# Exponentials over three PSUM banks in five of the eight halves of an attention, and a narrower last key tile

**Profile.** How to read it: one execution, slowest core, us unless ns; L and a number is a source line. 1 busy time by engine, 2 the same in 40 slices (tenths; PEclk the granted TensorE clock), 3 DMA queues, 4 the chain that set the end, 5 groups by cost and what they waited for, 6 DMA issues and landing times.

```text
span 3867.2 us, 86196 instructions
## 1 busy us (share of the span) xinstructions
PE 3650.5 (94%) x32286; PEld 1383.1 (36%) x32290; DVE 1791.0 (46%) x1797; ACT 2565.1 (66%) x2720; POOL 490.9 (13%) x1844
## 2 busy tenths in 40 slices
PE   6999999999989999999999999989888899897989
PEld 4333333334433333333333333332222223453444
DVE  3222222224377777777777777643121211343344
ACT  4999999993445555555555555479999999301321
POOL 1222222220000000000000000023222332001200
PEclk8999999999999999999999999999999999998989
DMA  5323232212111111111111110000000000000000
GB/s 174 102 78 105 83 101 82 97 69 65 56 38 39 38 40 40 40 39 38 39 38 39 43 38 1 1 23 4 4 4 4 4 29 2 20 24 1 0 12 28
DMA packets 104943, 162.72 MB, mean 42 GB/s; under 512 B 23108, under 2 KB 46048, under 8 KB 103104
## 3 DMA queue, kind: packets, MB, share of 16 engines
q1 hardware_dynamic: 104640, 158.16, 12.8%
HBM read 93.24 MB, written 64.88 MB: 41 GB/s over the span
## 4 chain that ended last, share of the span: by engine, by line
PE 70%; ACT 12%; issue 11%; DVE 4%; ACTq 1%; SPq 1%; DMA 1%; POOL 0%; DVEq 0%; POOLq 0%
PE ps L840 18%; PE ps L865 18%; ACT probs L1203 12%; PE ps L601 7%; PE ps L587 4%; PE ps L744 3%; PE ps L482 3%; PE ps L723 2%; PE ps L1012 2%; PE ps L1023 2%; PE ps L488 2%; PE ps L1071 2%; PE ps L1085 1%; PE ps L730 1%; PE ps L277 1%
## 5 line engine op out<-in xcount | busy, mean ns | idle before, releaser
L1203 ACT ACTIVATE probs<-ps 128x1024 f32<-128x1024 f32 x1632 | 1514.2, 1068 | 53.6 <-PE ps L587 53.4
L1301 ACT ACTIVATE probs<-ps 128x1024 f32<-128x1024 f32 x808 | 827.8, 1025 | 593.6 <-PE ps L840 579.4
L2093 DVE TENSOR_TENSOR vbuf<-vbuf,probs 128x1024 f32<-128x1024 f32 x784 | 952.8, 1223 | 329.8 <-ACT probs L1301 329.8
L601 PE MATMUL ps<-probs,vst 128*32 128x512 f32 x6528 | 860.5, 599 | 76.8 <-ACT probs L1203 76.3
L587 PE MATMUL ps<-qz,kst 32*128 32x512 f32 x3264 | 414.0, 495 | 22.2 <-issue 13.5
L587 PEld LDWEIGHTS ps<-qz,kst 32*128 32x128 f32 x3264 | 160.6, 182 | 707.8 <-issue 638.6
L1895 DVE COPY qs<-ps 128x512 f32<-128x512 f32 (+1 forms) x208 | 141.7, 681 | 577.9 <-PE ps L482 280.1
L1455 POOL CAST kst<-kb 128x128 fp32r (+1 forms) x816 | 250.5, 307 | 1228.7 <-PE ps L601 1132.5
L840 PE MATMUL ps<-probs,kb 64*64 64x512 f32 x2560 | 332.2, 589 | 0.0
L840 PE MATMUL ps<-probs,qz 64*64 64x512 f32 x2048 | 268.2, 594 | 6.7 <-issue 6.5
L865 PE MATMUL ps<-probs,qz 64*64 64x512 f32 x2048 | 267.3, 592 | 2.6 <-DVE kb L2118 1.8
(11 more groups left out here) (412 smaller groups left out, 3178.0 us busy)
## 6 DMA issues: line engine op xcount, KB each, us to landing
kv_scratch<-qs SPq DMA_DIRECT2D x192, 256.0 KB, 2.0
kb<-kv_scratch SPq DMA_DIRECT2D x72, 256.0 KB, 2.9
qz<-kv_scratch SPq DMA_DIRECT2D x64, 256.0 KB, 2.9
kb<-k_scratch SPq DMA_DIRECT2D x12, 816.0 KB, 7.0
vbuf<-in_L_ffn_W SPq DMA_DIRECT2D x32, 256.0 KB, 3.0
klo<-kv_scratch SPq DMA_DIRECT2D x32, 256.0 KB, 2.9
k_scratch<-klo SPq DMA_DIRECT2D x12, 512.0 KB, 4.1
qs<-kv_scratch SPq DMA_DIRECT2D x24, 256.0 KB, 3.0
```

The costliest lines, as they stand in the source:

```text
L601: mm = pe.matmul(ps[32 * j:32 * j + 32, 6 + half, :], vst[:, r, 32 * j:32 * j + 32], probs[:, r, j * HT:(j + 1) * HT], start=start, stop=stop)
L1203: act.activation(probs[:, r, b * T:(b + 1) * T].rearrange("p (h n) -> p h n", h=2), ps[:, 2 * buf:2 * buf + 2, :], ACT.Exp, scale=HD8 ** - ...
L1301: act.activation(pr1[:, (u + (u == LAST1) + 2 * odd) % 4], ps[:, 2 * b:2 * b + 2, :], ACT.Exp, scale=HD64 ** -0.5)\
L2093: dve.tensor_tensor(sum1[:, odd, h], sum1[:, odd, h], e, ALU.add).then_inc(s["added"], 1)
```

**Starting point.**

| | us |
|---|---|
| measured, median of 3 | 3873.33 (3866.7 to 3875.84) |
| profiled execution | 3869.18, span 3867.2 |
| TensorE busy | 3650.5 (94% of the span) |
| ScalarE busy | 2565.1 (66%) |
| VectorE busy | 1791.0 (46%) |
| GpSimd busy | 490.9 (13%) |
| third attention's exponentials | in the stretch 2540 to 3320 |

**Task.**

```python
def _L2_xattn_ref(query, key, value, Wq, bq, Wk, bk, Wv, bv, Wo, bo):
    ...
    HEAD_DIM = QUERY_DIM // NUM_HEADS            # 128 // 16 = 8
    SCALE = HEAD_DIM ** (-0.5)
    ...
    q = (query @ Wq + bq).reshape(B, Nq, NUM_HEADS, HEAD_DIM).transpose(0, 2, 1, 3)
    k = (key @ Wk + bk).reshape(B, Nk, NUM_HEADS, HEAD_DIM).transpose(0, 2, 1, 3)
    v = (value @ Wv + bv).reshape(B, Nk, NUM_HEADS, HEAD_DIM).transpose(0, 2, 1, 3)
    attn = jnp.einsum('bhqd,bhkd->bhqk', q, k) * SCALE
    attn = jax.nn.softmax(attn, axis=-1)
    out = jnp.einsum('bhqk,bhkd->bhqd', attn, v)
    out = out.transpose(0, 2, 1, 3).reshape(B, Nq, QUERY_DIM)
    return out @ Wo + bo
```

**Patch.** In halves 2, 3, 4, 5 and 7 of the third attention, an exponential covers three banks, 128x1536, and the scores lie in two buffers of three banks; the 201 blocks of a half (50 tiles of four heads and one block for the last tile) make 67 triples. In both attentions the last tile, which has 4 keys, gets one score block instead of four: GpSimd puts its keys on the diagonal blocks of a 128x128 tile, so that the four heads' scores lie in four bands of 32 partitions of one block; one exponential of 128x512 follows, and four value blocks of 32 rows each. In the third attention the key jobs of groups 2 and 3 are spread over both halves of the group before, one job per three tiles, where they were in its second half alone; keys are staged when the scores that used the slot are done, no longer when its values are. The loops of ScalarE go over one half each, and the third attention's staging is unrolled. Its core:

```diff
+TRIPLES = {2: 1, 3: 0, 4: 1, 5: 0, 7: 1}
+TURNED = {CENTRED: 2}
+CHUNKS_IN = {1: range(NC), 2: range(7), 3: range(7, NC), 4: range(7), 5: range(7, NC)}
+LAST3 = (G * SF + 1) // 3 - 1
+
+
+def pairs_after(u):
+    return 2 * ST if u == LAST3 else 3 * (u + 1) // 2
+
...
-                for u in range(m):
+                for u in range(min(m, SF - t0)):
                     mm = pe.matmul(ps[:, 4 + c % 2, u * P:(u + 1) * P], ctxT[:, (t0 + u) * P:(t0 + u + 1) * P],
                                    w8[:, n, 2, :], start=True, stop=True)
+                if t0 + m == ST:
+                    for j in range(G):
+                        mm = pe.matmul(ps[32 * j:32 * j + 32, 4 + c % 2, (m - 1) * P:m * P], ctxT[:, SF * P:SF * P + 32],
+                                       w8[:, n, 2, :], start=True, stop=True)
...
                 def next_keys(gh, c, p0, p1):
 
+                    g = gh // 2 + 1
                     if p0 == 0:
-                        if c == 0:
+                        if c == CHUNKS_IN[gh][0]:
                             pe.wait_ge(s["den_copied"], gh + DENS[layer])
                         else:
-                            pe.wait_ge(s["kv_moved"], KJOBS + (gh // 2 + 1) * NC - 1 + c)
-                    keys_spread(gh // 2 + 1, c, p0, p1, 6)
+                            pe.wait_ge(s["kv_moved"], KJOBS + g * NC - 1 + c)
...
-                def qk(half, t, r):
-                    pe.wait_ge(s["staged"], (t - TILES[layer]) * 2 + STAGED[layer] + 2)
+                def qk(half, t, r, tail=False):
+                    pe.wait_ge(s["staged"], (t - TILES[layer]) * 2 + STAGED[layer] + (2 if n == 0 else 1))
                     pe.wait_ge(s["exp_done"], (t - TILES[layer]) * 2 + UNITS[layer] + 2)
+                    if tail:
+                        pe.matmul(ps[:, 4 * r % (2 * RING), :], kst[:, r, :], qh[:, half, :], start=True, stop=True)\
+                            .then_inc(s["scores_ready"], 2)
+                    else:
+                        for j in range(G):
+                            band = slice(32 * j, 32 * j + 32)
+                            mm = pe.matmul(ps[:, (4 * r + j) % (2 * RING), :], kst[band, r, :], qh[band, half, :],
+                                           start=True, stop=True)
+                            if j % 2:
+                                mm.then_inc(s["scores_ready"], 1)
...
+                bank_free = [0] * (2 * RING)
+
+                def take(banks, done):
+                    pe.wait_ge(s["exp_done"], max(bank_free[b] for b in banks) + UNITS[layer] + RING)
+                    for b in banks:
+                        bank_free[b] = done
...
+                def qk_tail(gh):
+                    bank = (4 * SF + 2 * TURNED.get(gh, 0)) % (2 * RING)
+                    pe.wait_ge(s["staged"], (gh * ST + SF) * 2 + STAGED[layer] + 1)
+                    take((bank,), (gh + 1) * (2 * ST))
+                    pe.matmul(ps[:, bank, :], kst[:, SF % RING, :], qh[:, gh % 2, :], start=True, stop=True)\
+                        .then_inc(s["scores_ready"], 2)
+
+                def qk_triple(gh, u):
+                    bank = (TRIPLES[gh] + u) % 2 * 3
+                    heads = [divmod(3 * u + k, G) for k in range(3)]
+                    pe.wait_ge(s["staged"], (gh * ST + heads[-1][0]) * 2 + STAGED[layer] + 1)
+                    take(range(bank, bank + 3), gh * (2 * ST) + pairs_after(u))
+                    for k, (t, j) in enumerate(heads):
+                        band = slice(32 * j, 32 * j + 32) if t < SF else slice(0, P)
+                        mm = pe.matmul(ps[:, bank + k, :], kst[band, t % RING, :], qh[band, gh % 2, :], start=True, stop=True)
+                    mm.then_inc(s["scores_ready"], pairs_after(u) - pairs_after(u - 1))
 
                 def av(g, half, t, r, start, stop):
                     if start:
@@ -596,10 +649,18 @@
                             pe.wait_ge(s["kv_moved"], (g * 2 + half) * JOBS + 1)
                         elif g * 2 + half == CENTRED + 1:
                             pe.wait_ge(s["cov_copied"], 1)
+                        elif g * 2 + half > 1 and half:
+                            pe.wait_ge(s["kv_moved"], KJOBS + (g + 1) * NC + CHUNKS_IN[g * 2 + half][0] - 1)
+                    if n:
+                        pe.wait_ge(s["staged"], (t - TILES[layer]) * 2 + STAGED[layer] + 2)
                     pe.wait_ge(s["exp_done"], (t - TILES[layer]) * 2 + UNITS[layer] + 2 + RING)
                     for j in range(G):
-                        mm = pe.matmul(ps[32 * j:32 * j + 32, 6 + half, :], vst[:, r, 32 * j:32 * j + 32],
-                                       probs[:, r, j * HT:(j + 1) * HT], start=start, stop=stop)
+                        band = slice(32 * j, 32 * j + 32)
+                        if stop:
+                            mm = pe.matmul(ps[band, 6 + half, :], vst[band, r, band], probs[band, r, 0:HT], start=start, stop=stop)
+                        else:
+                            mm = pe.matmul(ps[band, 6 + half, :], vst[:, r, band], probs[:, r, j * HT:(j + 1) * HT],
+                                           start=start, stop=stop)
                     mm.then_inc(s["av_done"], 1)
...
+                def ring_jobs(gh, i):
+                    if gh in CHUNKS_IN:
+                        k = 2 * CHUNKS_IN[gh][0] + i - 2
+                        if i >= 2 and k // 2 in CHUNKS_IN[gh]:
+                            half_job(next_keys, gh, k)
+                    elif gh == CENTRED + 1:
+                        for k in range(V3_PARTS):
+                            if 2 + k * (ST // RING - 2) // V3_PARTS == i:
+                                half_job(values3, gh, k)
+
+                def values2(gh, t):
+                    jobs2(gh, t)
+                    av(gh // 2, gh % 2, gh * ST + t + TILES[2], t % RING, t == 0, t + 1 == ST)
+                    if t == RING - 1 and gh:
+                        previous_sums(gh)
+
+                def begin2(gh, step):
+                    if gh == 2 * NG:
+                        return
+                    if step == 0:
+                        queries_ready(gh // 2, gh % 2)
+                    if gh in TRIPLES:
+                        qk_triple(gh, step)
+                    elif step < 2:
+                        qk_pair(gh, 0, step)
+                def by_triples(gh):
+                    for i in range(ST // RING):
+                        last = i + 1 == ST // RING
+                        if i or gh - 1 not in TRIPLES:
+                            qk_triple(gh, 4 * i + 2)
+                        ring_jobs(gh, i)
+                        if last:
+                            begin2(gh + 1, 0)
+                        else:
+                            qk_triple(gh, 4 * i + 3)
+                        values2(gh, 3 * i)
+                        if last:
+                            begin2(gh + 1, 1)
+                        else:
+                            qk_triple(gh, 4 * i + 4)
+                        values2(gh, 3 * i + 1)
+                        if last:
+                            begin2(gh + 1, 2)
+                        else:
+                            qk_triple(gh, 4 * i + 5)
+                        values2(gh, 3 * i + 2)
...
+            def exps8_triples(gh, layer):
+
+                flat = probs[:, :, :].rearrange("p r n -> p (r n)")
+
+                def triple(i, v, last=False):
+
+                    bank = (TRIPLES[gh] + v) % 2 * 3
+                    act.wait_ge(s["av_done"], i * RING + (min(v, RING - 1) + gh * ST + TILES[layer] + 1))
+                    act.wait_ge(s["scores_ready"], i * (2 * RING) + (gh * (2 * ST) + UNITS[layer] + (2 * RING if last else pairs_after(v))))
+                    act.activation(flat[:, v * (3 * HT):(v + 1) * (3 * HT)].rearrange("p (h n) -> p h n", h=3), ps[:, bank:bank + 3, :],
+                                   ACT.Exp, scale=HD8 ** -0.5).then_inc(s["exp_done"], 3 if last else pairs_after(v) - pairs_after(v - 1))
+
+                with act.Fori(0, ST // RING - 1) as i:
+                    for v in range(4):
+                        triple(i, v)
+                for v in range(3):
+                    triple(ST // RING - 1, v, v == 2)
+
+            def exps8_loop(layer, ready, base, triples=False):
+                def unit8(gh, t, r, b):
+
+                    buf = (2 * r + b + (TURNED.get(gh, 0) if triples else 0)) % RING
+                    act.wait_ge(s[ready], gh * (2 * ST) + t * 2 + b + base + 1)
+                    act.activation(probs[:, r, b * T:(b + 1) * T].rearrange("p (h n) -> p h n", h=2),
+                                   ps[:, 2 * buf:2 * buf + 2, :], ACT.Exp, scale=HD8 ** -0.5).then_inc(s["exp_done"], 1)
+
+                for gh in range(2 * NG):
+                    if triples and gh in TRIPLES:
+                        exps8_triples(gh, layer)
+                        continue
+                    with act.Fori(0, ST // RING - 1) as i:
```

(132 more changed lines are left out.)

124 lines of the change are left out of this document (79 added, 45 removed).

**Effect.** Change in run time: -0.18%.

| | us |
|---|---|
| before, median of 20 | 3870.56 (3863.82 to 3877.05) |
| after, median of 20 | 3863.53 (3857.93 to 3869.36) |
| ratio | 0.9982, 95% interval 0.9976 to 0.9988 |
| profiled execution after | span 3859.8 |

The account below looks back on a forecast made before the run. The prediction took ScalarE's exponentials as the bound: about 20 us from triples in five halves and 15 us from tails in eleven make 35 us, less about 7 for the edges, giving 3845 us, range 3826 to 3861.

Parts of the forecast that it names:

- A triple starts every 1360 ns, a half takes 91 us: Third attention, ScalarE: three-bank exponentials start every 1360 ns; 67 take 91 us where 102 exponentials took 95 us.
- two forms of a copy: ScalarE column cost: copies of 512 and 1024 columns take 595 and 1024 ns, so about 0.84 ns a column.
- Three tiles need three score blocks: TensorE, third attention: three score blocks, three value blocks, one key job take about 4.8 us per four triples of 5.4 us.
- About 7 us for the edges: Taken from 35 us for more ScalarE loops, waits where buffer orders change, and first-attention key jobs holding tail gain.
- Staging isn't the bound: Staging of keys is released by the scores, so it was claimed not to bound; no size given.
- One key job per ring: TensorE, third attention: one key job of 0.46 us counted per three tiles, within about 4.8 us.
- 20 us forecast: Third attention: gain from triples in five halves, each 91 us instead of 95 us, about 20 us.
- The tail gives up to 1.4 us in each of eleven halves: Other eleven halves: last tile goes from two exponentials, 1.86 us, to one of 0.5 us; 15 us in all.
- The slow side that was named: TensorE, behind value blocks, delivers triples late: 0.2 us on 335 is 67 us, some 3905 us; slower had chance 0.06.

**Why the prediction was wrong.**

The prediction was a gain of 28 us (3845 us), with 3826 to 3861 us as its range; the change gives 7.0 us, ratio 0.9982 (0.9976 to 0.9988), a median of 3863.53 us against 3870.56.

**The main cause: ScalarE's saving is real, and most of it turned into waiting for TensorE.** Its exponentials are busy 25.3 us less, and its idle time in front of them grew by 15.3. Triples (exponentials over three banks) cost TensorE nearly as much as ScalarE: four of them with one job need 5.2 us of TensorE and 5.4 of ScalarE. That leaves next to nothing for the boundaries of the halves or for a second job. In the first attention, the narrow last tile costs TensorE what the wide one did. One ring of three tiles in a half of triples, TensorE's instructions in order (start, length, instructions):

```profile
2803.37 0.51 PE L642 MATMUL ps<-qz,kst 32*128 32x512 f32 x3
2803.81 0.64 PE L533 MATMUL ps<-ctxT,w 128*32 128x256 f32 x8
2804.47 0.51 PE L642 MATMUL ps<-qz,kst 32*128 32x512 f32 x3
2804.90 1.06 PE L662 MATMUL ps<-probs,vst 128*32 128x512 f32 x8
2805.90 0.50 PE L642 MATMUL ps<-qz,kst 32*128 32x512 f32 x3
2806.33 1.06 PE L662 MATMUL ps<-probs,vst 128*32 128x512 f32 x8
2807.33 0.50 PE L642 MATMUL ps<-qz,kst 32*128 32x512 f32 x3
2807.76 1.07 PE L662 MATMUL ps<-probs,vst 128*32 128x512 f32 x8
2808.76 0.51 PE L642 MATMUL ps<-qz,kst 32*128 32x512 f32 x3
```

**"A triple starts every 1360 ns, a half takes 91 us" was right.** 61 triples follow each other in 82.24 us, 1.348 us each; 67 would take 90.3. Pairs (exponentials over two banks) take 0.918 us (93.61 us for 102), so 512 more columns cost 0.430 us, 0.84 ns a column, and about 0.06 us per instruction is saved. The forecast had its 0.84 ns from what it called two forms of a copy, 595 ns for 512 columns and 1024 ns for 1024; the second is a SiLU in the kernel, which did no harm. Its base was a little high: a half of before took 94.2 us, not 95. The Trainium skill, "ScalarE: Activation LUTs", section "Step-by-step: what each stage is for", gives 0.833 ns an element for all functions tried; the trace agrees within about 1%.

**"Three tiles need three score blocks" is the step that failed in TensorE's sum.** They need four steps of three blocks each. A step of three bands takes as long as one of four: 0.43 us from the step at 2805.90 to the values at 2806.33, the same 0.43 us that four bands took in the kernel before. The Trainium skill, "TensorE: Matmul & The Clock Gate", section "Measured speedup vs the span model", puts the span of matmuls packed in bands at one matmul's time and about 4 ns for each further tile, by which, as an estimate, a step of three saves about 4 ns; the trace agrees.

TensorE's need per ring is 4 x 0.43 + 3 x 1.00 + 0.46 for the job (what a job took in the kernel before) = 5.18 us, where the forecast had 4.8. ScalarE's four triples take 4 x 1.348 = 5.39. So about 0.2 us of slack per ring is left and not 0.6. From the job at 2803.81 to the next step 0.66 us pass, but that step waits for ScalarE: it starts 0.15 us after an exponential has ended (2804.32). In a ring without a job the same step waits longer, and the ring is as long, 5.37 us (2912.05 to 2917.42):

```profile
2912.05 0.50 PE L642 MATMUL ps<-qz,kst 32*128 32x512 f32 x3
2913.13 0.50 PE L642 MATMUL ps<-qz,kst 32*128 32x512 f32 x3 [0.58 <-ACT probs L1332]
```

That this missing slack is what makes the boundaries dear is an argument from the sum; no run gave TensorE more room there.

**"About 7 us for the edges" was far too little.** A boundary between halves of triples costs ScalarE about 2.2 us, 1.9 of them in four waits, where it idled 0.6 between halves before, so that such a half gains 1.7 us (94.22 to 92.55) and not the 3.9 that the exponentials allow. With the next tile's keys copied ahead of this tile's values by GpSimd the half took 91.6 us: 1.0 us of the loss was the chain from value blocks to a copy of values to a copy of keys to the next half's scores. What the other 1.2 us wait for stays open; the two buffers in place of three are one possibility that no run tested. "Staging isn't the bound" holds within a half and fails at its edge.

**"One key job per ring" is not true of the last half,** which has 26 value jobs, two in most rings. At five places TensorE stood some 0.8 us between the two jobs, for VectorE's copy out of the bank that both use, and ScalarE then idled 1.0 to 1.1 us. The half took 99.8 us, where it had taken 94.5. With the second job moved one to two tiles on, the half took 94.8. So this half lost 5.3 us where about 4 were forecast as gain.

**The triples as a whole:** with the same kernel but pairs in all halves the third attention took 754.3 us, with triples 752.9. Of 20 us forecast, 1.4 were left. With triples and the second value job moved on it took 747.9, so triples were worth 6.4 us once that wait was gone.

**"The tail gives up to 1.4 us in each of eleven halves" failed in the first attention.** The halves between its first and its last stay at 98.48 us. The tail there in the changed kernel, then in the kernel before:

```profile
468.79 0.51 PE L589 MATMUL ps<-qz,kst 128*128 128x512 f32 x1
469.23 0.64 PE L490 MATMUL ps<-w,ctxT 128*32 128x128 f32 x16
469.41 0.60 ACT L1366 ACTIVATE probs<-ps 128x512 f32<-128x512 f32 x1
469.69 1.04 PE L662 MATMUL ps<-probs,vst 128*32 128x512 f32 x8
470.66 0.51 PE L594 MATMUL ps<-qz,kst 32*128 32x512 f32 x4
471.20 7.44 ACT L1346 ACTIVATE probs<-ps 128x1024 f32<-128x1024 f32 x8 [1.19 <-PE ps L594]
```

```profile
373.11 0.50 PE L587 MATMUL ps<-qz,kst 32*128 32x512 f32 x4
374.00 1.04 PE L601 MATMUL ps<-probs,vst 128*32 128x512 f32 x8
374.97 0.51 PE L587 MATMUL ps<-qz,kst 32*128 32x512 f32 x4
```

From the tail's scores to the next half's first scores TensorE needs 1.87 us after the change and 1.86 before: one block over 128 rows takes 0.44 us, as long as four over 32, and a job (left out of the rows of before) and the values of the tile before stand behind it. ScalarE is done with the tail in 0.6 us and waits 1.19. Of what the first attention gained, 2 to 4 us (788.9 and 791.1 to 787.1), 1.2 lie in its last half, behind which no half follows (98.55 to 97.31 us); the rest is scatter of single halves, which took up to 1.4 us more in the traces of before. With the value jobs of the second attention cut by half, the halves took 96.8 us and the wait behind the tail was still 1.10: the values of the last full tile, behind which the next half's scores stand, started there 0.05 us after ScalarE's exponential for them had ended (464.34). That points to the order of scores and values, with scores one tile ahead, and not to the length of those jobs alone; no run changed the order. In the third attention, with pairs in all halves and the tail, the job places and the staging of the changed kernel, halves 2 to 5 came from 94.22 to 93.9 us, 0.3 of the 1.4 us forecast. Halves 0, 1 and 6 of the third attention gained 4.3 us together, as much as was forecast for their tails, but no run separates the tail, the job places and the staging there.

**The slow side that was named,** triples delivered late through the whole half, did not occur: the 61 triples of a half run without a wait. TensorE was late at the edges and at the double jobs.

The sum: 4.0 us in the first attention and 7.0 in the third (8.0 in halves 2 to 5, 4.3 in halves 0, 1 and 6, 5.3 lost in the last) by the first pair of traces, 1.8 and 6.4 by the second trace of before, against 7.0 us (4.6 to 9.3 by the interval) measured over the whole program. The stretches outside these two attentions, nearly the same work in all, came to 2316.2 and 2326.0 us in two traces of the same kernel and 2319.8 in that of the changed one.

**What to carry to other kernels.**

When one engine's instructions are made wider, count the other engine's work per new unit: TensorE's score step of three bands cost the same 0.43 us as one of four, so three quarters of the blocks per step meant four steps for three. Where two engines run in step, look for the edges and the doubled jobs before adding up savings: a shorter tile is worth only what the next tile's scores can come earlier. Two jobs that share one bank should not stand next to each other in an in-order queue: five such places cost 5.0 us here.

**What was not expected.**

- One score block of 128 rows took TensorE 0.44 us, from 468.79 to the job at 469.23, as much as four blocks of 32 rows side by side (0.43 us).
- Two traces of the same kernel differ by 5.9 us (1678.0 and 1683.9) in the stretch between the attentions; in the 34 us behind the first attention TensorE's granted clock was 0.90 in one and 0.84 in the other: more of that stretch ran at 1.2 instead of 2.4 GHz. TensorE was busy 27.1 of the 34 us there in both, where it had been busy 9.3 of the last 9.7 us of the attention. The difference is nearly the size of the whole gain; how much of it comes from the clock is not shown.
